# Side-row loads for the last scatters issued between the two bodies of the first layer pass

## The edit

In SyncE's program, the LAYER1 pass is written out as its two bodies (and the loop for more bodies, which is empty here). The wait for the unit stores, the wait for the side stores and `load_sides` now stand behind the traffic of body 0 and ahead of that of body 1; before they stood behind the last stores of the pass. The other engines' programs are the same.

```diff
-            pass_traffic(LAYER1, 0, (SIDE3, SLOTS - 1, SIDE - 1))
+            body_traffic(LAYER1, 0, 0, a0, (SIDE3, SLOTS - 1, SIDE - 1))
+            sp.wait_ge(s_uow, UOW_ALL)
+            for u in range(2):
+                sp.wait_ge(s_sidew[u], before("side", LAYER1, 0, nb) * 16)
+            load_sides()
+            body_traffic(LAYER1, 0, 1, a0 + 1, (LAYER1, 0, a0 + 1, 1))
+            rest(sp, nb, a0, lambda j, b: body_traffic(LAYER1, 0, j, b, (LAYER1, 0, b, 1)))
             for u in range(2):
                 sp.wait_ge(s_out[u], before("body", LAYER2, 0, nb))
                 settled(sp)
                 results(LAYER1, 0, BODIES - 1, u)
-            sp.wait_ge(s_uow, UOW_ALL)
-            for u in range(2):
-                sp.wait_ge(s_sidew[u], before("side", LAYER1, 0, nb) * 16)
-            load_sides()
             pass_traffic(LAYER2, 0, None)
```

## What the kernel has to compute

```python
edge_index = jnp.stack([src, dst])
x = _layernorm(x + _L0_gnn_ref(x, edge_index, edge_weight))      # 10 steps
x = _layernorm(x + _L1_gnn_ref(x, src, dst, edge_weight, W, b))
x = _layernorm(x + _L2_gnn_ref(x, edge_index, W, b))
x = _layernorm(x + _L3_gnn_ref(x, edge_index, edge_attr_40, ...))

# what every layer does with the edges (first of them):
row, col = edge_index
norm = edge_weight / (deg_w[row] + 1e-10)
def step(h, _):
    msg = jax.ops.segment_sum(norm[:, None] * h[col], row, num_segments=N_NODES)
    return (1.0 - ALPHA) * msg + ALPHA * x, None
```

## The kernel as it stood

| what | value |
|---|---|
| measured time, median of 3 runs | 3435.62 us (3428.37 to 3439.94) |
| the profiled execution: its time, its span | 3433.39 us, 3431.8 us |
| busy share of the span: VectorE, TensorE, GpSimd, ScalarE | 69%, 55%, 51%, 27% |
| last chain: DVE, PE, issue, POOL, DMA | 33%, 22%, 22%, 12%, 5% |
| indirect scatters into `out` from `late` | 112, mean 998 ns |

### Profiler output for the unedited kernel

One profiled execution on the slowest core, in us unless ns is written; L12 is line 12 of the kernel. 1 busy time (PEld: TensorE's weight loads), 2 busy tenths in 40 slices (PEclk: granted clock), 3 DMA queues, 4 the chain that ended last, 5 costly groups with the idle time before them and its releaser, 6 DMA issues.

```text
span 3431.8 us, 45018 instructions
## 1 busy us (share of the span) xinstructions
PE 1878.4 (55%) x13086; PEld 1504.3 (44%) x13086; DVE 2379.5 (69%) x4849; ACT 940.7 (27%) x1914; POOL 1753.4 (51%) x1788
## 2 busy tenths in 40 slices
PE   7997687775888554455455544453544343214121
PEld 6775454554776443344344443343433343213111
DVE  7897888872555777798898987988898984103113
ACT  8775222211112222232232322222222221001000
POOL 7774366666777500053433535433353525277774
PEclk9998788887999555555555555555555555555555
DMA  2342444436332454422323223232323222202100
GB/s 61 75 101 60 105 105 107 105 86 186 78 83 60 118 146 134 148 76 92 107 93 105 81 91 108 79 97 87 109 65 99 68 68 67 78 20 49 50 24 10
DMA packets 258229, 298.67 MB, mean 87 GB/s; under 512 B 152882, under 2 KB 192164, under 8 KB 257958
## 3 DMA queue, kind: packets, MB, share of 16 engines
q1 hardware_dynamic: 164502, 187.61, 18.6%
q0 software_dynamic: 52416, 51.15, 7.8%
q10 hardware_dynamic: 41168, 58.36, 5.1%
HBM read 174.60 MB, written 126.49 MB: 88 GB/s over the span
## 4 chain that ended last, share of the span: by engine, by line
DVE 33%; PE 22%; issue 22%; POOL 12%; DMA 5%; ACT 4%; DVEq 1%; SPq 1%; POOLq 0%; ACTq 0%
POOL shared L675 7%; PE ps L1772 5%; POOL out L679 5%; PE ps L1781 4%; DVE uns L1614 3%; PE ps L1788 3%; DVE same L1312 3%; DVE late L1715 2%; PE ps L1878 1%; DVE lns L1422 1%; PE ps L1912 1%; DVE same L1190 1%; DMA shared<-d_zero 1%; PE ps L1908 1%; PE ps L1883 1%
## 5 line engine op out<-in xcount | busy, mean ns | idle before, releaser
L675 POOL DMA_INDIRECT shared<-d_table,pidx x560 | 629.0, 1123 | 317.2 <-issue 167.5
L1953 PE MATMUL ps<-shared,same_s 128*128 128x48 f32 (+1 forms) x1792 | 411.4, 416 | 263.4 <-ACT same_s L1072 263.4
L1953 PEld LDWEIGHTS ps<-shared,same_s 128*128 128x128 f32 x1792 | 391.7, 330 | 275.3 <-issue 267.6
L675 POOL DMA_INDIRECT shared<-in_node_table,idx x392 | 412.0, 1051 | 132.1 <-issue 119.4
L823 POOL COPY pidx<-ptr 128x14 int32 x48 | 15.8, 329 | 760.1 <-DVE shared L1465 397.5
L1943 PE MATMUL ps<-same,shared 128*48 (+3 forms) x1792 | 156.1, 220 | 446.3 <-DVE shared L1465 446.3
L1943 PEld LDWEIGHTS ps<-same,shared 128*48 128x48 f32 (+1 forms) x1792 | 150.9, 196 | 507.2 <-issue 507.2
L1781 PE MATMUL ps<-same 128*128 128x512 f16 (+1 forms) x1176 | 288.5, 411 | 75.4 <-DVE same L1302 44.5
L1038 ACT ACTIVATE late<-late 128x672 f32<-128x672 f32 x266 | 201.4, 761 | 449.8 <-DVE late L1609 224.8
L1772 PE MATMUL ps<-same 128*128 128x128 f16 x4116 | 247.9, 221 | 15.8 <-issue 9.1
L1772 PEld LDWEIGHTS ps<-same 128*128 128x128 f16 x4116 | 237.6, 99 | 30.9 <-issue 27.2
(11 more groups left out here) (246 smaller groups left out, 3923.5 us busy)
## 6 DMA issues: line engine op xcount, KB each, us to landing
same<-d_hilo SPq DMA_DIRECT2D x112, 224.0 KB, 3.9
d_table<-late SPq DMA_DIRECT2D x60, 343.0 KB, 2.4
late<-in_x_dense ACTq DMA_DIRECT2D x28, 672.0 KB, 5.2
out<-late ACTq DMA_DIRECT2D x28, 672.0 KB
shared<-d_y SPq DMA_DIRECT2D x46, 336.0 KB
d_z<-late SPq DMA_DIRECT2D x46, 336.0 KB, 3.4
d_pref<-late SPq DMA_DIRECT2D x42, 343.0 KB
same<-d_src SPq DMA_DIRECT2D x28, 448.0 KB, 4.7
```

Source lines behind the costliest of these rows:

```text
L675: pool.indirect_dma_start(dst, None, table, bass.IndirectOffsetOnAxis(ap=index, axis=0), bounds_check=rows - 1, oob_is_err=False).then_inc ...
L1953: mm(dst, same_s[:, k * P:(k + 1) * P], msg_f[:, u, k * width:(k + 1) * width], start=(k % GR == 0), stop=False)
```

## On the chip

Change in run time: -1.7%.

| | before | after |
|---|---|---|
| time, median | 3436.26 us (4 runs, 3428.37 to 3439.94) | 3376.34 us (4 runs, 3374.57 to 3378.27) |
| profiled span | 3431.8 us | 3375.5 us |
| GpSimd busy in the span | 1753.4 us | 1752.2 us |

The ratio after to before is 0.9831, 95% interval 0.9818 to 0.9845: 60 us less by the medians, 56 by the two profiled spans. The work is the same to within 1.2 us of GpSimd's busy time; only its place changed.

A forecast was written before the change was run, and what follows sets the result against it. The prediction took GpSimd's order of work to bound the kernel between LAYER1 and LAYER2. Idle time of 61.8 us removed, less 7 us for later gathers, gave 55 us gained and a forecast of 3380 us, range 3368 to 3391.

The forecast's parts named there:

- The main cause: Between LAYER1 and LAYER2: issuing the side loads earlier takes GpSimd's idle time of 61.8 us off the path.
- GpSimd's order of work bounds this stretch: Between LAYER1 and LAYER2: 56 scatters take about 72 us with every other engine idle, LAYER2 gathers standing behind them on GpSimd.
- The scatters no slower beside working engines: Scatters beside LAYER1's body 1: not slowed, since 56 took 73 us beside busy engines against 72 us alone.
- Given back by queueing: LAYER1 body 1: first stage load queues behind side loads; gathers start at about 2881, not 2870.89, second chunk's end 7 us later.
- the delay hid there: LAYER1 body 1: VectorE turns to its messages only about 2910, so the gathers' delay costs only the scatters' start.
- The sum, 61.8 - 7 = 55 us: From the LAYER2 gathers on: idle time removed less later gathers, so all work moves forward by 55 us.
- the first term: GpSimd between last LAYER1 gather and first side scatter: the idle time of 61.8 us leaves the path.
- The feared other side: LAYER1: 13 us of side loads delay arithmetic, scatters slow the rest, LAYER1 ends over 60 us later; about 3450 us, slower 0.01.

## Afterwards

### Why the prediction was right, and where it was off

**The main cause held.** The prediction said that the gain is an idle gap of GpSimd between two passes, which earlier loads let it fill. The 60 us (3436.26 to 3376.34 us, ratio 0.9831, 0.9818 to 0.9845) come from there. Before the change GpSimd stood idle for 61.8 us between its last gather of the pass LAYER1 and the first of 56 scatters of side rows into `out`, because SyncE, which issues in program order, issued the loads of those rows behind LAYER1's last stores; with the loads ahead of the traffic of LAYER1's second body (the second of its two pairs of chunks) this gap is 0.3 us. That the overlap with this body makes most of the gain, and not the load's own 13 us, was shown by a kernel with the early loads in which the scatters had to wait for LAYER1's stores again: it took 3420.55 us, so about 44 of the 60 us were gone.

**GpSimd's order of work bounds this stretch: right, but what counts is the amount that is left.** The prediction said that the other engines idle for 72 us because the LAYER2 gathers stand behind the scatters, which is true and reads as if that idle stretch were the loss. With late loads and the same 56 scatters moved behind the LAYER2 gathers, these gathers started some 70 us earlier and the kernel took 3435.39 us, no change (ratio 1.0001, 0.9990 to 1.0011): the other engines were idle for 98 us later instead. The change helped because it put GpSimd's work into a gap of GpSimd, not because it let the others start.

**The scatters no slower beside working engines: right to 1 us.** From the first scatter to the index copy behind the last it was 73.4 us alone and is 74.4 us with 35 of the 56 beside VectorE and TensorE (2915.25 to 2989.62).

**Given back by queueing: mechanism right, size a little over.** The stage load fills the tile that body 1's gathers write to, and these wait for it. The prediction had the first gather of body 1 start 10 us later, because this load queues behind the side loads, and the last of them end 7 us later; its own working, 10 us less some 4 of waiting between the chunks, gives 6. Counted from the last side store, an event that the change doesn't touch, the first starts 8.1 us later (16.2 against 8.1) and the last one 5.3 us later (54.9 against 49.6). The wait is in SyncE's queue: the stage load landed 11 us after its own issue with 3.4 MB ahead of it, and 4 without, and with the loads issued behind it the delay of the first gather was gone (8.1 us). The Trainium skill, page "DMA: Bandwidth & Descriptors", section "Queues, rings and completion order", says that each DMA engine takes the descriptors of one ring in order; the 11 us against 4 agree with it. VectorE took up body 1's messages only some 51 us after the side store, so the delay hid there, as predicted.

**The sum, 61.8 - 7 = 55 us: close to the trace, 5 us under the medians.** Between the two profiles the first LAYER2 gather moved by 55.2 us, made up of 61.5 us of idle time less 5.3 us of later gathers and 1.0 us of slower scatters; so the two small errors, 7 for 5.3 and nothing for 1.0, nearly cancel. The medians differ by 59.9, and where the other 5 us come from stays open. One candidate is the first term, which took the idle time of one execution for that of the kernel. In the profile of before LAYER1's last table store came 98.3 us after the last side store; in the four other profiles, one of them with SyncE's old order of loads, it came after 102.4 to 102.8. The old path ran through that store and the new one doesn't, so a typical execution of before may have had about 4 us more to lose; 55.2 + 4.1 = 59.3 would fit the medians. The three kernels whose path runs through that store spread over 10.8 to 13.8 us from run to run (4 to 19 runs each), the two whose path doesn't over 3.7 and 5.3 (4 and 5 runs). This rests on one profile of each kernel and is argued, not shown: executions differ by as much elsewhere. In the five profiles the last side store stands at 2859.0 to 2866.5 us, though the programs are the same up to there, and from the first LAYER2 gather to the end it took 381.9 us before and 384.6 with the change.

**The feared other side did not come.** The prediction's way to a slower kernel was that the 13 us of side loads, ahead of body 1's loads on one queue, delay LAYER1's arithmetic. LAYER1's last table store was issued 102.8 us after the last side store with the loads ahead of body 1 and 102.4 with the old order of loads, in the kernel with the scatters behind the LAYER2 gathers: 13 us of loads on that queue cost the layer's arithmetic nothing that can be seen.

### What to carry to other kernels

Where an engine issues transfers in program order, look for loads whose inputs have long been ready but that stand behind the last store of a stage, and at the gap they leave in the engine that uses them. Count the work that the busiest in-order engine still has when the stage ends: here 56 scatters moved into that engine's own gap of 61.8 us gained 55 us in the trace, and the same scatters moved only behind other work on it gained nothing, although they set the other engines free 70 us earlier. A large load put ahead of a small one on the same queue was paid for by the small one (11 us to landing against 4); see first that the small one has slack.

### What the runs showed of the hardware that was not expected

LAYER1's arithmetic took 4 us less in the profile of before than in the other four, and the TensorE clock goes with it. Over the 100 us behind the last side store TensorE was busy for 52.5 us in the profile of before and for 56.5 us in each of the four others. In the windows of before, the granted clock was at its upper level (1.00, 2.4 GHz) from some 4 us behind the side store, while body 0's first chunk was in work:

```profile
2866.90:2870.90 4.00, 2.06 (x19) 1.84 (x18) 0.30 (x2) 1.84 (x2) 0.01 (x1) 1.00 0.55 174
2870.90:2913.50 42.60, 21.52 (x106) 17.62 (x106) 14.87 (x23) 3.98 (x6) 30.46 (x29) 0.61 0.28 60
```

The kernel after had less of that level in the same stretches, counted from its side store:

```profile
2863.09:2867.09 4.00, 2.35 (x15) 2.02 (x13) 0.00 (x0) 1.50 (x1) 0.00 (x0) 0.82 0.96 355
2867.09:2909.69 42.60, 22.82 (x96) 18.57 (x96) 13.94 (x23) 4.32 (x8) 26.59 (x26) 0.55 0.36 109
```

What TensorE did just before was the same: it stood idle for 26.43 us and then ran 28 matmuls. TensorE's timeline of before, then of after:

```profile
2863.80 4.72 PE L1941 MATMUL ps<-same,shared 128*48 x28 [26.43 <-DVE shared L1465]
2870.45 1.73 PE L1951 MATMUL ps<-w_sb,same_s 48*128 48x48 f32 x14 [1.94 <-ACT same_s L1070]
...
2859.99 5.45 PE L1943 MATMUL ps<-same,shared 128*48 x28 [26.43 <-DVE shared L1467]
2867.38 2.68 PE L1953 MATMUL ps<-w_sb,same_s 48*128 48x48 f32 x14 [1.94 <-ACT same_s L1072]
```

The same 14 matmuls behind them took 1.73 us in one execution and 2.68 in the other. Why the level differs between executions of the same instructions was not settled.
